# Reordering the two attentions of a gated two-layer block: order of turned scores, place of GpSimd's low parts, number of constant matmuls, gate biases

## What was changed

For the cross attention TensorE makes both halves of batch entry 0's turned scores ahead of turning entry 1's maxima (before: one half ahead, one behind), with constant matmuls around that turn. GpSimd takes the third low part after both null-value products (before: ahead of them), and the fourth after its divisions (before: ahead). There are 8 constant matmuls in place of 17 ahead of the turned tokens of the norm between the attentions, and 4 more in the latent attention. Both gates put their bias matmuls ahead of the wait for the tokens; the second gate reads its logits from PSUM without a copy.

```diff
+    def spread_bias(self, pe):
+        pe.wait_ge(self.s_w, 32)
+        for b in range(NT):
+            pe.matmul(self.S.ps[:, self.bank, b * E:b * E + E], self.S.ones_row[:, :], self.brow[:, :],
+                      start=(b == 0), stop=False, skip_group_check=True)
     def logits(self, pe):
         pe.wait_ge(self.s_split, 2)
-        pe.wait_ge(self.s_w, 32)
         for b in range(NT):
             out = self.S.ps[:, self.bank, b * E:b * E + E]
-            pe.matmul(out, self.S.ones_row[:, :], self.brow[:, :], start=True, stop=False)
...
         if self.top_of_probs:
-            self.S.link(dve.tensor_copy(self.lg[:, :, :], logits))
-            self.S.link(dve.tensor_reduce(self.top[:, :], self.lg[:, :, :], AX.X, ALU.max))
-            dve.tensor_tensor(self.pr[:, :, :], self.lg[:, :, :], self.row(self.top[:, :]), ALU.subtract).then_inc(self.s_sub, 1)
+            self.S.link(dve.tensor_reduce(self.top[:, :], logits, AX.X, ALU.max))
+            dve.tensor_tensor(self.pr[:, :, :], logits, self.row(self.top[:, :]), ALU.subtract).then_inc(self.s_sub, 1)
...
             pool.wait_ge(nx.s_lo, 1)
-            for i in range(REST, REST + 3):
+            for i in range(REST, REST + 2):
                 W.low(pool, i)
             for b in range(NT):
                 cross.null_values(pool, b)
-            W.low(pool, REST + 3)
+            W.low(pool, REST + 2)
             for b in range(NT):
                 for half in range(2 if b < NT - 1 else 1):
                     cross.divide_on_pool(pool, b, half)
+            W.low(pool, REST + 3)
             pool.wait_ge(n2.s_lo, 1)
...
             kv.keys(pe, 1, low=True)
+            gate0.spread_bias(pe)
             pe.wait_ge(n0.s_lo, 1)
             gate0.logits(pe)
...
             cross.turn_maxima(pe, 0)
             S.keep_clock(pe, 0, 2)
-            cross.turned_scores(pe, 0, 0)
+            for half in range(2):
+                cross.turned_scores(pe, 0, half)
+            pe.wait_ge(cross.s_mx, 3)
+            S.keep_clock(pe, 4, 3)
             cross.turn_maxima(pe, 1)
-            cross.turned_scores(pe, 0, 1)
+            S.keep_clock(pe, 4, 2)
             cross.turned_scores(pe, 1, 0)
...
             la.biases(pe)
-            S.keep_clock(pe, 7, 17)
+            S.keep_clock(pe, 7, 8)
             n2.turn(pe)
...
             la.turned_scores(pe, 0, 0)
+            S.keep_clock(pe, 2, 4)
             la.turn_maxima(pe, 1)
             la.turned_scores(pe, 0, 1)
...
-            S.keep_clock(pe, 3, 5)
+            gate1.spread_bias(pe)
+            S.keep_clock(pe, 3, 4)
             pe.wait_ge(la.s_lo, 1)
             gate1.logits(pe)
```

More of the change, by code:

```diff
@@ L704, in logits @@
                     mm = pe.matmul(out, self.S.zt[:, ap, k, b * P:b * P + P],
-                                   self.w[:, wp, k, :], start=False, stop=(n == 3 * KD - 1))
+                                   self.w[:, wp, k, :], start=False, stop=(n == 3 * KD - 1), skip_group_check=True)
                     n += 1
```

## The program it belongs to

```python
x = x + tanh(g_xattn[0]) * L0_xattn(layernorm(x), ctx)    # depooling and a small projection
x = x + tanh(g_ffn[0])   * L0_ffn(layernorm(x))           # gate, top 2 of 8 experts, width 1024
x = x + tanh(g_xattn[1]) * L1_xattn(layernorm(x), ctx)    # "cross": 16 heads of 64, a null key, own layernorm
x = x + tanh(g_ffn[1])   * L1_ffn(layernorm(x))           # "latent" attention, then gate and experts
...
# L1_xattn
sim = einsum('bhid,bhjd->bhij', q * 64 ** -0.5, k)        # k, v: null row and 128 context rows
out = einsum('bhij,bhjd->bhid', softmax(sim), v) @ Wout
out = (out - mean(out)) * rsqrt(var(out) + EPS) * ln_scale + ln_bias
...
# L1_ffn
scores = einsum('bhsk,bhtk->bhst', Q[..., :8], K) / sqrt(8)
mla_out = concat(softmax(scores) @ V, zeros) @ o_w + o_b
probs = softmax(mla_out @ router_w + router_b)            # top 2 of 8, renormalised
h1 = gelu(mla_out @ w1 + b1);  h2 = h1 @ w2 + b2
out = hs + 0.3 * einsum('bse,ebsd->bsd', combine, h2)
```

## Baseline

| what | value |
|---|---|
| time, median of 3 | 304.23 us |
| profiled execution, its own time | 304.59 us |
| its span on the slowest core (core 7) | 302.9 us |
| spans of all cores | 299.0 to 302.9 us |
| mean granted TensorE clock of the cores | 0.956 to 0.971 |
| busy: TensorE, VectorE, ScalarE, GpSimd | 90%, 63%, 61%, 55% |
| granted clock at 197.5 to 200.5 us, 222 to 224 us, 243 to 251 us | 0.50 |
| copy of the second gate's logits on the chain (L717) | 0.19 us |
| bias matmuls of the second gate's logits on the chain (L700), for each batch entry | 0.31 us |

### One profiled run, no edit

The page is one execution under the profiler, slowest core; times in us unless marked ns, Lnnn a source line. Parts: engine busy times, 40 slices in busy tenths (PEclk is TensorE's granted clock), DMA queues, the critical chain, the costliest instruction groups (busy, mean ns, idle before and its releaser), DMA issues. The chain is left out here.

```text
span 302.9 us, 6566 instructions; the slowest of 8 cores (299.0 to 302.9 us)
## 1 busy us (share of the span) xinstructions
PE 273.2 (90%) x2669; PEld 223.3 (74%) x2669; DVE 190.5 (63%) x371; ACT 185.2 (61%) x316; POOL 166.0 (55%) x177
## 2 busy tenths in 40 slices
PE   1998786999999999999999999599999689999993
PEld 1677575878888888888888748486747367888882
DVE  3736879897568947373746465966735871774443
ACT  3573866869656686776758665576233464974550
POOL 3183496668998979788795529883106000470000
PEclk9999998999999999999999999979979958999999
DMA  7999856876776395859676624630000000000001
GB/s 198 239 270 326 303 178 174 253 243 190 257 218 216 89 310 164 253 132 225 215 209 216 204 77 134 181 107 2 0 0 2 2 2 0 3 1 2 0 2 36
DMA packets 24971, 42.66 MB, mean 141 GB/s; under 512 B 1842, under 2 KB 17260, under 8 KB 24940
## 3 DMA queue, kind: packets, MB, share of 16 engines
q1 hardware_dynamic: 24780, 42.10, 46.3%
q10 hardware_dynamic: 160, 0.14, 0.1%
HBM read 41.97 MB, written 0.26 MB: 139 GB/s over the span
## 5 line engine op out<-in xcount | busy, mean ns | idle before, releaser
L222 POOL TENSOR_TENSOR g_ws_split<-g_ws_raw,g_ws_split 128x512 bf16<-128x512 f32 x104 | 128.9, 1273 | 87.0 <-ACT g_ws_split L215 63.9
L878 PE MATMUL banks<-g_sh_zt,g_ws_split 128*128 128x256 bf16 x960 | 114.3, 274 | 7.2 <-DVE g_e_hg L938 5.0
L878 PEld LDWEIGHTS banks<-g_sh_zt,g_ws_split 128*128 128x128 bf16 x960 | 93.6, 98 | 20.7 <-DVE g_e_hg L938 6.7
L215 ACT ACTIVATE g_ws_split<-g_ws_raw 128x1024 bf16<-128x1024 f32 x72 | 72.0, 1055 | 3.5 <-DMA g_ws_raw<-in_L_xattn_Wkv 3.3
L897 PE MATMUL banks<-g_ws_split,g_e_hg 128*128 128x256 bf16 x576 | 70.6, 273 | 0.6 <-DVE g_e_hg L938 0.6
L897 PEld LDWEIGHTS banks<-g_ws_split,g_e_hg 128*128 128x128 bf16 x576 | 56.5, 98 | 7.9 <-issue 0.9
L938 DVE TENSOR_TENSOR g_e_hg<-banks,g_e_hg 128x512 bf16<-128x512 f32 x48 | 33.0, 688 | 31.9 <-ACT g_e_hg L922 31.7
L932 DVE SCALAR_TENSOR_TENSOR banks<-banks,g_eb_col,g_e_acted 128x256 f32<-128x256 f32 x64 | 28.1, 485 | 26.2 <-PE banks L878 26.2
L922 ACT ACTIVATE g_e_hg<-banks 128x512 bf16<-128x512 f32 x48 | 28.6, 596 | 21.7 <-DVE banks L932 21.2
L916 ACT ACTIVATE g_e_acted<-banks,g_eb_col 128x256 f32<-128x256 f32 x64 | 26.8, 470 | 18.9 <-PE banks L878 18.9
L222 DVE TENSOR_TENSOR g_ws_split<-g_ws_raw,g_ws_split 128x2048 bf16<-128x2048 f32 x10 | 24.4, 2440 | 0.1
(11 more groups left out here) (268 smaller groups left out, 304.2 us busy)
## 6 DMA issues: line engine op xcount, KB each, us to landing
g_ws_raw<-in_L_ffn_W SPq DMA_DIRECT2D x22, 1024.0 KB, 6.4
g_ws_raw<-in_L_ffn_w SPq DMA_DIRECT2D x16, 512.0 KB, 4.5
g_ws_raw<-in_L_xattn_Wkv SPq DMA_DIRECT2D x4, 1024.0 KB, 9.0
g_ws_split<-in_L_ffn_W SPq DMA_DIRECT2D x2, 1024.0 KB, 22.7
g_ws_raw<-in_L_xattn_Wq SPq DMA_DIRECT2D x1, 1024.0 KB, 6.4
g_ws_raw<-in_L_xattn_Wout SPq DMA_DIRECT2D x1, 1024.0 KB, 5.2
dp_ctx<-in_ctx SPq DMA_DIRECT2D x1, 512.0 KB, 4.8
g_sh_x<-in_x SPq DMA_DIRECT2D x1, 256.0 KB, 3.4
```

Source lines behind the costliest of these rows:

```text
L215: act.activation(self.split[:, i % self.SPLIT, 0, cols], self.source(i)[:, cols], ACT.Copy).then_inc(self.s_high, 1)
L222: last = eng.tensor_tensor(self.split[:, i % self.SPLIT, 1, cols], self.source(i)[:, cols], self.split[:, i % self.SPLIT, 0, cols], ALU.su ...
L878: mm = pe.matmul(self.S.ps[:, bank, i * T:(i + 1) * T], self.in_weights(which, wp)[:, k, m * P:m * P + P], self.S.zt[:, ap, k, :], start=( ...
```

## Forecast, written ahead of the run

Between the cross attention's scores and the last experts, one chain through VectorE, TensorE and ScalarE was taken to set the time. 3.0 + 2.4 + 0.4 - 0.5 = 5.3 us gave 298.9 us, 8 times in 10 between 297.0 and 301.3.

## On the chip

New time over old: 0.9833, so faster.

The changed kernel takes 298.5 us (median of 4 runs, 297.68 to 299.79) against 304.23 us (302.39 to 304.4). The ratio is 0.9833, 95% interval 0.9807 to 0.9859: 5.1 us less, between 4.3 and 5.9. The forecast was 298.9 us. Three executions among the later measurements (337.3, 339.1 and 321.1 us) ran in a slower state of the chip and are left out of every time and ratio.

A forecast was written before the change was run, and what follows sets the result against it.

The forecast's parts named there:

- VectorE waits for GpSimd's low part, and ScalarE waits for scores that stand behind the second maxima; together 3.0 us.: Cross attention: entry 1's maxima 2.5 us earlier, ScalarE's second exponentials right after the copy of the maxima; 3.0 us gained.
- The warning that GpSimd's null product may touch VectorE: Cross attention: GpSimd's null product may again touch VectorE; no size of its own beside the 3.0 us.
- The 17 constant matmuls hold up the turned tokens; 8 of them give 2.4 us.: Norm between the attentions: the turn starts 2.9 us earlier, is 0.5 slower at half clock; 2.4 us gained.
- A fallen clock in the latent projection costs 0.5 us.: Projection behind the norm: with fewer matmuls the clock may stay at 0.50 into it; 0.5 us charged.
- The strongest way to end slower, a half clock through all three projections: Both output projections and latent projection at clock 0.50: 11 us lost against 5.8 gained, some 309.5 us; slower: 0.04.
- The second gate gives 0.4 us.: Second gate: the copy of 0.19 us and part of the bias matmuls go; about 0.4 us gained.
- The first gate and the 4 matmuls in the latent attention are worth nothing.: First gate's logits and 4 extra matmuls in the latent attention: put at nothing, since TensorE waits there for VectorE.
- TensorE runs gapless from 258 us on, so all gains reach the end.: From 258 us to the end TensorE has no gaps, so what the chain ahead loses comes off the total.
- The four terms: Cross attention 3.0, norm 2.4 and second gate 0.4 us gained, less 0.5 us for the clock in the projection.
- the charge that did not fall due: The 0.5 us charged for a clock staying at 0.50 into the projection behind the norm.
- the two large terms: Cross attention's waits, 3.0 us, and the norm's constant matmuls, 2.4 us.

The follow-up runs named there:

- three of the single parts: GpSimd's order, TensorE's order of the turned scores, and 8 for 17 constant matmuls, each alone on the kernel before: 300.65, 301.55 and 301.8 us.
- run 20: Not a follow-up run: "run" is a verb here, for the 20 single-row bias matmuls TensorE had done ahead of the clock's fall in the kernel before.

## Looking back

### Why the prediction held, and where its terms were off

The forecast was 298.9 us and 298.5 was measured. The main cause is the cross attention: from the last low part of its queries to its root (ScalarE's square root in its own norm) it takes 26.7 us in place of 30.2, 3.4 of the 5.5 us that the stretches lose. Three things make up the 3.4. GpSimd's part is the largest: with GpSimd's new order alone, VectorE's cast of the first maxima took 0.23 in place of 1.07 us and the second maxima came 2.05 us earlier. TensorE's new order of the turned scores brings about 0.5 us more. And 0.9 us is the clock: before, it fell to 0.50 in this stage on 5 of the 8 cores, which then took 30.2 us against 29.3 on the other three; in the changed kernel it falls there on none. Either order alone takes the fall away, so with GpSimd's alone the stage lost 2.96 us (the kernel took 300.65 us), and with the scores' alone 1.65 us (301.55 us), where the maxima stayed late and ScalarE's second exponentials started 0.3 in place of 1.4 us behind the copy of the maxima. The rest of the gain is the norm (1.3 us) and the second gate (0.8 us).

Step by step:

- *VectorE waits for GpSimd's low part, and ScalarE waits for scores that stand behind the second maxima; together 3.0 us.* Right in both, and 3.4 us measured. The 3.0 us were read on a core whose clock had fallen there, and the forecast did not set the clock's share apart: on the five such cores the gain is 3.4 us, on the three others 2.5. The warning that GpSimd's null product may touch VectorE came true, for about 0.5 us on the second maxima, which is why they came 2.05 and not 2.5 us earlier. The Trainium skill ("SBUF — State Buffer", section "SBUF: two separate sides") says that VectorE and GpSimd share a pair of SBUF ports as an exclusive lock, and that a VectorE operation with two SBUF inputs contends with a GpSimd one that reads SBUF. The trace agrees for the difference of two SBUF tensors (1.14 us beside GpSimd, 0.17 without). The operations that read PSUM were not held up: three of them took 1.89 us beside GpSimd's low part, two took 1.28 us without it.
- *The 17 constant matmuls hold up the turned tokens; 8 of them give 2.4 us.* The mechanism is right, the size was twice too large: this is the step that missed. The 5.53 us of the 17 were read on the slowest core, one of two whose clock fell there; at full clock they take 3.6 us, and the turned low part came 3.11 us after the tokens, 1.85 after the change. With 8 for 17 alone it was 1.86, and the time 301.8 us. For a core whose clock falls, 2.4 was about right: such a core took 4.8 us with the 17, and 2.3 and 2.8 us on the two of the changed kernel. It was the count of such cores that the forecast did not look at. (It also put the end of the eighth matmul near 222.4; the trace has 222.99, behind the tokens at 222.81, which changes the term by under 0.2 us.)
- *A fallen clock in the latent projection costs 0.5 us.* It didn't: with 8 matmuls the projection has the full clock on all 8 cores, alone and in the change. The strongest way to end slower, a half clock through all three projections, did not occur either.
- *The second gate gives 0.4 us.* Its stretch gave 0.83, and by a term that the forecast did not have: the 4 constant matmuls that are left end at 247.5 us, 1.4 us after the low part of the tokens (246.1), so they set the start of the logits and the fifth, 0.43 us at half clock, was on the path. The copy with its gap is 0.21 us. The biases gave hardly anything, 0.95 us ahead of the constants in place of twice 0.52 behind. With the gates' parts alone the stretch shrank by the same 0.83 us, and the time by 0.2%. What the forecast missed altogether is the price behind it: in all four kernels with the new gate (alone, in the change, and in the change without either group of added constant matmuls) the clock comes back no earlier than 7.2 us behind the last low part of the latent attention's exponentials, and with the old gate it did so 3.9 to 5.2 us behind on 25 of 32 cores. With an early return the old gate took 55.3 us from that low part to the end, and the new one, with a clock that had fallen at the same moment, 55.6.
- *The first gate and the 4 matmuls in the latent attention are worth nothing.* The latter holds for the attention itself, 19.82 us with or without them; whether they delay the clock's return into the last experts is not settled (298.3 us without them, and the intervals overlap). The first gate's logits come 0.17 us earlier, and of that at most 0.1 us is left ahead of the cross attention.
- *TensorE runs gapless from 258 us on, so all gains reach the end.* They did (the last stage has 49.3 us in both), but gapless is not the same as even: that stage takes 48.4 to 50.1 us depending on how far into it the clock is 0.50. In three of the single parts this gave up to 0.9 us more that the whole change did not get.

The four terms were off by +0.4, -1.1, +0.5 (the charge that did not fall due) and +0.4 us. That they cancelled to +0.2 us, and the forecast came within 0.4 us of the measured time, is luck in the sizes; that the two large terms rest on the waits named for them is not.

### What to carry to other kernels

Before costing a fixed block of filler work on the slowest core, read the same lines on the other cores: where the clock differs between them, the slowest core can show the exception. A background engine that shares a resource with the engine on the critical path should do its bulk work where that engine reads PSUM or waits, not beside its short SBUF operations; here that was 2 us for moving two calls. And the times of single parts don't add up when each shifts the moment at which the clock falls or comes back: here 9.3 us by parts and 5.1 as a whole. Compare stretches of the trace beside the totals, on cores with the same clock, and look behind a saving for what it does to the clock: the gate's 0.8 us stood against a later return of the clock.

### What the runs showed of the hardware that was not expected

The clock can fall while TensorE has no idle time in its rows. Windows of the kernel before, core 7 (start and end, length, busy times of TensorE, its weight loads, VectorE, ScalarE, GpSimd, granted clock, DMA share, GB/s):

```profile
220.00:221.00 1.00, 1.00 (x10) 0.54 (x8) 0.97 (x4) 0.00 (x0) 0.00 (x0) 1.00 0.00 0
221.00:222.00 1.00, 1.00 (x5) 0.35 (x4) 0.60 (x4) 0.43 (x2) 0.00 (x0) 0.61 0.00 0
222.00:223.00 1.00, 1.00 (x4) 0.38 (x3) 0.78 (x3) 1.00 (x1) 0.00 (x0) 0.50 0.00 0
```

TensorE is busy in every microsecond, as it is from 214 us on, and ahead of the fall it had run 20 bias matmuls that use a single row (L1434, L1440) and the first of the constant matmuls. That happened on 2 of 8 cores before, on 2 of 8 after and on 6 of 8 with GpSimd's order alone, by the same program text up to the fall; I did not test what it hangs on. The Trainium skill ("TensorE: Matmul & The Clock Gate", section "What's actually happening") describes the clock's monitor as free-running against the kernel, which would let the same text meet it at different moments; that cores of one execution differ here agrees with it.

The same VectorE operations that took 0.17 to 0.24 us alone took 0.79 to 1.14 us beside GpSimd, and a GpSimd piece of the low part takes about 1.13 us (four in 4.50): the operations grow to about the length of one GpSimd instruction, whatever their own size.
